# Softmax division on ScalarE, three-operand forms on VectorE, in a gated attention and expert kernel

### What does this kernel compute?

```python
def xattn(input1, input2, ...):             # input1 = layernorm(x), input2 = ctx, each 8 x 256 x 512
    theta_x = einsum('ld,bdt->btl', theta_w, input2) + theta_b
    phi_x = einsum('ld,bdt->blt', phi_w, input1) + phi_b[:, None]
    p = softmax(einsum('btl,bls->bts', theta_x, phi_x), axis=-1)
    t_x = einsum('bts,bsl->blt', p, einsum('ld,bdt->btl', g_w, input1) + g_b)
    h = relu(normalised over (1, 2) of t_x * ln_gamma + ln_beta)
    return einsum('ol,blt->bot', out_w, h) + out_b[None, :, None] + input2

def ffn(x, Wg, Wu, Wd, Wr, temperature):
    weights = golden_weights(x, Wr, temperature)      # one weight for each token and expert
    h = silu(einsum('btd,edf->betf', x, Wg)) * einsum('btd,edf->betf', x, Wu)
    return einsum('bte,betd->btd', weights, einsum('betf,efd->betd', h, Wd))

x = x + tanh(g_xattn[0]) * xattn(layernorm(x), ctx, ...)
x = x + tanh(g_ffn[0]) * ffn(layernorm(x), Wg, Wu, Wd, Wr, temperature)
```

### What does the change do?

The four multiplications of probabilities by their reciprocals leave VectorE; ScalarE does them as activations with a scale for each partition, one after the relu, two after the attended values, one after the token copies. On VectorE four operations take the form with a scalar and two tensors: the normalised input (its second tensor is the reciprocal deviation, broadcast along the row), the variance plus epsilon, the difference of means, and gate times up.

```diff
+            def divided(b, which):
+                for j in which:
+                    act.wait_ge(rinv_ready, b + 1)
+                    nc.scalar.activation(prob[:, j], prob[:, j], ACT.Copy, scale=rinv[:, j:j + 1]).then_inc(prob_ready, 1)
...
                 if i >= 2:
                     relu(i - 2)
+                divided(i, (0,))
...
                 if i >= 1:
                     attended(i - 1)
+                divided(i, (1, 2))
                 act.wait_ge(gx_mm, i + 1)
...
                 if i >= 3:
                     tokens_high(i - 3)
+                divided(i, (3,))
...
-                nc.vector.tensor_scalar(ve1[:], mv1[:, :, 1], LN_EPS, None, ALU.add).then_inc(ve1_ready, 1)
+                nc.vector.scalar_tensor_tensor(ve1[:], mv1[:, :, 1], LN_EPS, mv1[:, :, 1], ALU.add, ALU.max) \
+                    .then_inc(ve1_ready, 1)
...
-                    nc.vector.tensor_scalar(in1[:, j], acc[:, b * CT + j, :], mv1[:, j, 0:1], rstd1[:, j:j + 1],
-                                            ALU.subtract, ALU.mult).then_inc(in1_ready, 1)
+                    nc.vector.scalar_tensor_tensor(in1[:, j], acc[:, b * CT + j, :], mv1[:, j, 0:1],
+                                                   rstd1[:, j:j + 1].broadcast_to([P, T]),
+                                                   ALU.subtract, ALU.mult).then_inc(in1_ready, 1)
...
-                nc.vector.tensor_tensor(dh[:], mvh[:, 0:1], muh[:], ALU.subtract).then_inc(mu_read, 1)
+                nc.vector.scalar_tensor_tensor(dh[:], mvh[:, 0:1], 1.0, muh[:], ALU.mult, ALU.subtract).then_inc(mu_read, 1)
...
-                dve.wait_ge(rinv_ready, i + 1)
-                for j in range(TT):
-                    nc.vector.tensor_scalar(prob[:, j], prob[:, j], rinv[:, j:j + 1], None, ALU.mult) \
-                        .then_inc(prob_ready, 1)
...
-                nc.vector.tensor_tensor(to, to, flat(gt[:, (t22, t12, t21)[k - 1]]), ALU.mult).then_inc(hm_done, 1)
+                nc.vector.scalar_tensor_tensor(to, to, 1.0, flat(gt[:, (t22, t12, t21)[k - 1]]), ALU.mult, ALU.mult) \
+                    .then_inc(hm_done, 1)
```

### What does the profiler show before the change?

One profiled execution on the slowest core, in us unless ns is written; L12 is line 12 of the kernel. 1 busy time (PEld: TensorE's weight loads), 2 busy tenths in 40 slices (PEclk: granted clock), 3 DMA queues, 4 the chain that ended last, 5 costly groups with the idle time before them and its releaser, 6 DMA issues.

```text
span 1178.8 us, 12457 instructions
## 1 busy us (share of the span) xinstructions
PE 1083.2 (92%) x4936; PEld 503.5 (43%) x4936; DVE 677.7 (57%) x900; ACT 393.7 (33%) x490; POOL 472.3 (40%) x377
## 2 busy tenths in 40 slices
PE   5887887987799999999999999999999999999998
PEld 2454453433344443444444444444444444444443
DVE  2796997696273737373737373738373837373652
ACT  2364555542233413331333133313331333131310
POOL 1363674344626342634253425342534253421211
PEclk9898998998899999999999999999999999999999
DMA  4221200110201010100011101110011001000002
GB/s 128 105 72 36 72 19 1 37 36 0 72 1 41 32 36 1 39 33 36 1 29 44 36 1 30 43 36 1 29 44 36 1 25 47 1 1 1 1 35 107
DMA packets 22057, 39.61 MB, mean 34 GB/s; under 512 B 2672, under 2 KB 3312, under 8 KB 22000
## 3 DMA queue, kind: packets, MB, share of 16 engines
q1 hardware_dynamic: 20864, 38.29, 9.3%
q10 hardware_dynamic: 1136, 0.53, 0.2%
HBM read 34.62 MB, written 4.19 MB: 33 GB/s over the span
## 4 chain that ended last, share of the span: by engine, by line
PE 59%; DVE 23%; issue 10%; POOL 6%; ACT 2%; DMA 1%; DVEq 0%; SPq 0%; POOLq 0%; ACTq 0%
PE pair L1478 10%; PE pair L1482 10%; PE pair L1480 10%; PE pair L1538 9%; PE pair L1540 9%; PE pair L1539 9%; DVE ut L1214 8%; DVE ut L1154 5%; POOL hl L548 1%; DVE gt L1154 1%; DVE gt L1062 1%; PE pair L1376 1%; PE pair L1348 1%; PE pair L1364 1%; ACT hh L796 1%
## 5 line engine op out<-in xcount | busy, mean ns | idle before, releaser
L1478 PE MATMUL pair<-xoh,woh 128*128 128x512 f16 x896 | 342.2, 382 | 41.9 <-DVE ut L1154 18.8
L1480 PE MATMUL pair<-xol,woh 128*128 128x512 f16 x896 | 342.0, 382 | 0.0
L1482 PE MATMUL pair<-xoh,wol 128*128 128x512 f16 x896 | 341.8, 382 | 0.0
L1226 DVE SCALAR_TENSOR_TENSOR acc<-pair,coef,acc 128x512 f32<-128x512 f32 x128 | 95.9, 750 | 207.1 <-PE pair L1540 207.1
L1538 PE MATMUL pair<-wdh,hh 128*128 128x512 f16 x512 | 195.3, 381 | 6.4 <-DVE acc L1226 5.8
L1539 PE MATMUL pair<-wdl,hh 128*128 128x512 f16 x512 | 195.3, 381 | 0.0
L1540 PE MATMUL pair<-wdh,hl 128*128 128x512 f16 x512 | 195.1, 381 | 0.0
L1154 DVE SCALAR_TENSOR_TENSOR ut<-pair,up_coef,ut 128x1024 f32<-128x1024 f32 x80 | 102.3, 1279 | 114.4 <-PE pair L1482 99.9
L1478 PEld LDWEIGHTS pair<-xoh,woh 128*128 128x128 f16 x896 | 88.1, 98 | 157.9 <-DVE ut L1154 22.8
L548 POOL TENSOR_TENSOR hl<-ut,hh 128x1024 f16<-128x1024 f32 x48 | 103.1, 2150 | 113.9 <-ACT hh L796 107.0
L1482 PEld LDWEIGHTS pair<-xoh,wol 128*128 128x128 f16 x896 | 88.1, 98 | 107.3 <-issue 2.8
(11 more groups left out here) (162 smaller groups left out, 1132.0 us busy)
## 6 DMA issues: line engine op xcount, KB each, us to landing
raw<-in_L_ffn_Wg_dram SPq DMA_DIRECT2D x8, 1024.0 KB, 5.1
raw<-in_L_ffn_Wu_dram SPq DMA_DIRECT2D x8, 1024.0 KB, 5.3
raw<-in_L_ffn_Wd_dram SPq DMA_DIRECT2D x8, 1024.0 KB, 7.5
acc<-in_x_dram SPq DMA_DIRECT2D x8, 512.0 KB, 4.7
out_dram<-acc SPq DMA_DIRECT2D x16, 256.0 KB, 2.0
ut<-in_ctx_dram SPq DMA_DIRECT2D x7, 512.0 KB, 3.8
ut<-in_ctx_dram ACTq DMA_DIRECT2D x1, 512.0 KB, 3.9
wol<-in_L_xattn_ln_gamma_dram SPq DMA_DIRECT2D x1, 256.0 KB, 5.9
```

What stands on the lines that cost most here:

```text
L1226: nc.vector.scalar_tensor_tensor(a, ps_down[d % 2], coef[:, s % 2, d:d + 1], a, ALU.mult, ALU.add) \
L1478: nc.tensor.matmul(ps[:, t], a, xoh[:, q, left, k], start=(k == 0 and not more), stop=False, skip_group_check=True)
L1480: nc.tensor.matmul(ps[:, t], a, xol[:, q, left, k], start=False, stop=False, skip_group_check=True)
L1482: last = nc.tensor.matmul(ps[:, t], b, xoh[:, q, left, k], start=False, stop=(k == 1), skip_group_check=True)
```

### How fast was the old version?

| what | value |
|---|---|
| device time, median of 3 | 1179.07 us |
| profiled execution: time, span | 1180.68 us, 1178.8 us |
| granted TensorE clock, mean | 0.981 |
| PE busy | 1083.2 us (92%) |
| VectorE (DVE) busy | 677.7 us (57%) |
| ScalarE (ACT) busy | 393.7 us (33%) |
| GpSimd (POOL) busy | 472.3 us (40%) |
| busy in 100 to 200 us: PE, DVE, ACT, POOL | 76.62, 79.08, 52.06, 54.61 us |
| division of the probabilities, L1062, all 32 | 23.4 us of DVE |
| gate times up, L1214, all 48 | 122.2 us of DVE |
| PE waiting for DVE in 545 to 1140 us | 10.2 us for ut L1154, 8.0 us for gt L1154 |

### What happened to the run time?

New time over old: 0.9974, so close to no change.

The changed kernel took 1177.62 us (median of 20 runs, 1174.90 to 1180.55) beside 1180.17 us for the kernel before (20 runs, 1176.62 to 1182.33). The ratio is 0.9974, with a 95% interval of 0.9963 to 0.9984: 3.1 us less, and within 0.3%.

What follows compares the result with a forecast made beforehand. TensorE was taken to set the expert stage's pace from about 200 us, unchanged; in the attention stage's chain of waits, 6 us gained against 4 us lost made 2 us less: 1177 us, 8 chances in 10 for 1170 to 1184.

Steps and rivals of the forecast that it cites:

- The division: Attention stage: moved off VectorE, statistics start earlier, 1.2 us gained in turns 1, 2, 4, 5, 6; 6 us gained, 4 lost.
- the normalised input: Attention stage, VectorE: its new form moves nothing that is last, so no change in time.
- Gate times up: Expert stage, VectorE: 3.06 us, mostly waiting for a GpSimd subtraction; the new form leaves the 48 products at no change.
- The loss in turns 3 and 7: Attention: three ScalarE blocks ahead of token copies and of the weight rounding GpSimd waits for in turn 3; 4 us lost.
- the two small operations: VectorE, variance plus epsilon and difference of means: their new forms move nothing that is last.

### Why was the prediction right, and where two of its terms were not?

The prediction was 1177 us, within 0.3%, range 1170 to 1184; 1177.62 us was measured, a ratio of 0.9974 (0.9963 to 0.9984). That the middle of the range was hit is in part luck: two terms were wrong, with opposite signs. The division was put at 2 us of gain (6 us won, 4 us lost) and brought 3.9 us; the normalised input was put at nothing and cost 3.0 us.

**The cause.** The division on ScalarE is the whole gain: moved there with nothing else changed, it made the kernel faster by about 3.9 us (0.9967, interval 0.9952 to 0.9981). The new form of the normalised input is a loss: alone it made the kernel slower by 3.0 us (1.0025, 1.0013 to 1.0037), as much as all four new forms together (1.0026). The whole change measured 3.1 us less. The two single ratios multiply to 0.9992, and the measured change lies 0.0018 below that; the three intervals leave room for that, so whether the parts help each other stays open.

**Gate times up: right.** The prediction held that the new form changes nothing, since the 3.06 us are mostly a wait for a subtraction of GpSimd. All 48 products cost 122.4 us after and 122.2 us before. With GpSimd's remainder made from one tensor instead of two (the true remainder left out) they took 1.2 to 2.0 us, and the kernel fell by 27 us (0.9769). This is the rule of the Trainium skill, SBUF — State Buffer, section "Who interferes with whom": a VectorE instruction with two SBUF inputs contends with a GpSimd instruction that reads SBUF. The trace agrees for both forms: the product ends 1.08 us after the subtraction's end in the old one and in the new. In both the instruction reads two tensors; a scalar more in the instruction does not change how many tensors it reads.

**The division: right in its mechanism, short in its size.** The attention runs in turns 0 to 7, one for each batch. The prediction counted 1.2 us gained in each of turns 1, 2, 4, 5 and 6, because the statistics of the attended values no longer stand behind four blocks on VectorE. From the reciprocal to these statistics the time fell by 1.1 to 1.2 us in turns 2, 5 and 6, where the four blocks had taken 3.5 to 3.6 us beside a busy GpSimd. In turns 1, 3 and 4, where they had taken 1.7 us, it rose by 0.7 to 0.8 us, because ScalarE puts a block and its own waiting work ahead of the attended values. What was not counted is a collision that went away: in the turn from 5 to 6 VectorE's difference of means, on a single column, had taken 1.04 us beside a sum of GpSimd, and took 0.16 us once it came before that sum. The net of the part was 3.9 us, not 2. With the division left out altogether the kernel gained 8.7 us over the one with all four forms and the division on VectorE. ScalarE gave back about 2.6 us of that by the ratios, which is not clear of the noise.

**The loss in turns 3 and 7: half right.** The prediction put 4 us there, on the token copies behind three blocks and on weight rounding that GpSimd waits for. It called that two and a half blocks, but at its own 0.76 us a block 4 us is five. The turn from 3 to 4 did grow, by 1.59 us, and by the token copies: from the reciprocal of turn 3 to the addition of the attention it took 6.80 instead of 5.24 us, and VectorE waited there for ScalarE's copies. With the division moved alone, where the normalised input had its old and shorter form, it took 6.81 us, so that form added nothing there. With two blocks put behind the copies it took 6.33 us. GpSimd's rounding was not late: the row that the prediction points at, at 113.24 us, lies behind the reciprocal of turn 4, and it began at 113.00 us after the change. Turn 7 showed none of the loss: its reciprocal came 18.99 us after that of turn 6, 18.93 us before, and the addition 9.91 us behind that, 9.97 us before.

**The normalised input: wrong.** The prediction said that it and the two small operations move nothing that is last. The two blocks rose from 1.00 to 1.41 us with VectorE alone, and from 1.97 to 3.24 us in turn 6, where VectorE ran straight from the statistics through them to the mean and the tokens. The term left out was 3.0 us. Not all of it is the blocks' own: in the trace with this form alone, turns 2 to 7 grew by 3.38 us, of which 1.28 us came in one turn in which TensorE's output product ran at a lower granted clock (3.52 instead of 1.96 us). The longer form could have been read: an operation of VectorE with a scalar and two SBUF tensors of this size took 0.74 us in the kernel before, the plain scalar form 0.5 us. The Trainium skill bears on it in VectorE: DVE Perf Modes, section "The perf-mode tier table": on float32 in SBUF tensor_scalar runs at twice the rate of tensor_tensor. The trace agrees in the direction for the form with a scalar and two tensors, which the table does not list: 0.50 against 0.70 us for 512 columns, less than a factor of two.

**What stays open.** How the gain of the turns becomes the gain of the kernel. With the division moved alone the reciprocal of turn 7 came 2.16 us earlier in the trace, yet the first gate times up came at 243.02 us, 243.03 us before. A stretch of GpSimd behind its reduction, in which the profile shows no wait, took 7.29 instead of 6.57 us, and TensorE's products behind it ran longer at the lower level of its clock (granted clock 0.65 from 200 to 208 us, 0.79 before). By the first product of the second step the lead was 3.79 us, after a stretch with a granted clock of 0.87 from 280 to 320 us, where it was 0.80 before. After the whole change the lead was 1.50, 0.48 and 2.30 us at the same three places, with 0.88 in that stretch. These are single executions. That moving the division makes the kernel faster rests on the medians of the runs; how much of it comes by way of the clock was not isolated.

### What carries over to other kernels?

Before an operation is rewritten in another form, count the tensors it reads from SBUF: a scalar per partition that is broadcast into a second tensor cost 40% more here (0.50 to 0.70 us a block) and 3 us of the kernel, and a scalar beside two tensors bought nothing. A wait for a neighbour is not cured by the form of the waiting instruction; taking one tensor from the neighbour's instruction was worth 27 us. And work that is released earlier can collide, or miss a collision: with the token copies put first, 0.65 us gained in one turn were lost as 1.86 us two turns later, when GpSimd's earlier sums stood in the way of two operations on a single column; with the division moved, one of these had come clear of such a sum and gained 0.88 us.

### What did the runs show of the hardware that was not expected?

A GpSimd operation that reads one tensor (128x1024, 2.77 us) held up a VectorE operation with two tensors only in its first part. The products of gate and up that began 0.15, 0.20 and 0.55 us after it took 1.97, 1.91 and 1.57 us: all ended 2.1 us after GpSimd's start, while GpSimd was still at work. One that began 1.46 us after it was not delayed at all (1.23 us, the time of a product with GpSimd idle). Beside the two-tensor subtraction of 2.13 us the wait lasted to its end. The Trainium skill, SBUF — State Buffer, section "SBUF: two separate sides", has the pair of ports held for the whole instruction; the two-tensor case agrees, the one-tensor case here does not.

The same wait does not scale with the work: an operation on a 128x1 column took 1.04 or 1.19 us beside GpSimd's sums, and 0.16 or 0.22 us alone.
